# A tail of its own for the last two blocks of a state-space attention layer, in one program of four layers

### What is the reference?

```python
x_text = layernorm(tokens)
topv, topi = top_k(Q @ K.T / sqrt(32), 32)              # each head keeps its 32 largest scores
attn = zeros_like(scores).at[..., topi].set(softmax(topv))
c_t = attn.mean(over heads) @ (x_vision @ Wv)
x = layernorm(x_text, g_norm_in, b_norm_in)
scale_in, shift_in = split(c_t @ W_film_in + b_film_in, 2)
x = x * (1.0 + mod_gate * scale_in) + mod_gate * shift_in
y = s4d(x, ...)                                         # a convolution over the 512 tokens of a batch, by rfft and irfft
scale_out, shift_out = split(c_t @ W_film_out + b_film_out, 2)
y = y * (1.0 + mod_gate * scale_out) + mod_gate * shift_out
xt = x_text + y
xt = xt + gelu(layernorm(xt, g_ffn, b_ffn) @ W1 + b1) @ W2 + b2
tokens = tokens + tanh(g_xattn[0]) * layernorm(xt, g_norm_out, b_norm_out)
```

### Which lines change?

The loop ends after the last tile's four rounds. What the last two blocks still need is written out behind it for each engine, in another order: GpSimd forms the last tile's probabilities before it modulates the tile before; TensorE takes the last inverse transform before block 2's feed-forward part. The last block has buffers and banks of its own (two large tables of the setup, no longer needed, lend the space; its four `up` products lie in four banks, its four hidden parts in four buffers). The norms of the two blocks are applied on VectorE, two of the four square roots are an iteration on VectorE (`root`) in place of ScalarE's, the second norm with the addition to the tokens is two instructions a tile on VectorE (`finish`) in place of a pass on ScalarE and two on GpSimd, and the last block's end is done in two halves of two tiles. One semaphore more (`z_laid`) is declared.

```diff
@@ -2015,7 +2015,7 @@
     CHUNK = DIM // 4
-    END = ROUNDS * TILES + 42
+    END = ROUNDS * TILES
     with ExitStack() as ctx:
@@ -2056,10 +2056,16 @@
         mag, cmag = angle, cang
+        over = coarse[:].rearrange("p d c -> p (d c)").rearrange("p (k n) -> p k n", k=4)
+        hidden_last = fine[:].rearrange("p d b -> p (d b)")[:, 0:4 * BLOCK].rearrange("p (k n) -> p k n", k=4)
+        znT_last = over[:, 2, :]
+        ms, half_ms = cang[:, 0, 0:J], cang[:, 1, 0:J]
+        bits, guess = two_n[:, 0:J], two_n[:, J:2 * J]
         rows = angle[0:COARSE].rearrange("p d b -> p (d b)")
...
         four = lambda v: v.rearrange("p (f d) -> p f d", f=FREQ)
+        yr_last, yi_last = four(over[:, 0, :]), four(over[:, 1, :])
         yr, yi, kern, kernT = four(room[:, 0, :]), four(room[:, 1, :]), room[:, 2, :], four(room[:, 3, :])
@@ -2125,7 +2131,9 @@
 
-        assert END > ROUNDS * J * BLOCKS + 40
+        turned_bank = lambda i: SCORES if i == TILES - 1 else FILM
+        film_bank = lambda i: SPILL if i == TILES - 1 else FILM
+        UP = (SCORES, SPILL, XC, XS)
 
@@ -2155,13 +2163,15 @@
                     pe.wait_ge(prob_done, i + 1)
-                    if i:
+                    if i == TILES - 1:
+                        pe.wait_ge(s_kept, TILES)
+                    elif i:
                         pe.wait_ge(f_kept, i)
...
                         for h in range(2):
-                            mm = pe.matmul(ps[0:CC, FILM, c * PART:(c + 1) * PART],
+                            mm = pe.matmul(ps[0:CC, turned_bank(i), c * PART:(c + 1) * PART],
                                            prob[:, i % 2, h * KEYS + c * CC:h * KEYS + (c + 1) * CC], m.ident[:],
@@ -2172,7 +2182,7 @@
                         r = CC + 1 - c
-                        mm = pe.matmul(ps[:, FILM, :], probT[0:r, i % 2, c, :], values[0:r, i // J * 2 + c, :],
+                        mm = pe.matmul(ps[:, film_bank(i), :], probT[0:r, i % 2, c, :], values[0:r, i // J * 2 + c, :],
                                        start=(c == 0), stop=(c == 1))
@@ -2190,23 +2200,25 @@
                 def backward(b, l):
+                    bank, real, imaginary = (XS, yr_last, yi_last) if b == LAST else (ACC, yr, yi)
                     if l == 0:
                         pe.wait_ge(yr_done, 2 * b + 2)
-                        if b:
+                        if b == 0:
+                            pe.wait_ge(kr_done, FREQ)
+                        elif b < LAST:
                             pe.wait_ge(y_kept, b)
-                        else:
-                            pe.wait_ge(kr_done, FREQ)
-                    for s, (table, part) in enumerate(((cos, yr), (sin, yi))):
+                    for s, (table, part) in enumerate(((cos, real), (sin, imaginary))):
                         for f in range(FREQ):
-                            mm = pe.matmul(ps[:, ACC, l * PART:(l + 1) * PART], table[:, f, l * PART:(l + 1) * PART], part[:, f, :],
+                            mm = pe.matmul(ps[:, bank, l * PART:(l + 1) * PART], table[:, f, l * PART:(l + 1) * PART], part[:, f, :],
                                            start=(s == 0 and f == 0), stop=(s == 1 and f == FREQ - 1))
...
                     pe.wait_ge(normed1, J * (b + 1))
+                    bank = XC if b == LAST else ODD
                     for j in range(J):
-                        mm = pe.transpose(ps[:, ODD, j * PART:(j + 1) * PART], zn[:, j, :], m.ident[:])
+                        mm = pe.transpose(ps[:, bank, j * PART:(j + 1) * PART], zn[:, j, :], m.ident[:])
                     mm.then_inc(z_turned, 1)
@@ -2233,6 +2245,21 @@
                         mm = pe.transpose(ps[:, EVEN, j * PART:(j + 1) * PART], y[:, j * PART:(j + 1) * PART], m.ident[:])
+                    mm.then_inc(y_turned, 1)
+
+                def up_last(c):
+                    if c == 0:
+                        pe.wait_ge(znT_kept, BLOCKS)
+                    pe.matmul(ps[:, UP[c], :], w1[:, c * PART:(c + 1) * PART], znT_last, start=True, stop=True).then_inc(h_ready, 1)
+
+                def down_last(c):
+                    pe.wait_ge(hid_ready, 4 * LAST + c + 1)
+                    pe.matmul(ps[:, FILM, :], w2[:, c, :], hidden_last[:, c, :], start=(c == 0), stop=(c == 3)).then_inc(a_ready, 1)
+
+                def turn_y_last(half):
+                    pe.wait_ge(y_kept, LAST + 1 + half)
+                    for j in (2 * half, 2 * half + 1):
+                        mm = pe.transpose(ps[:, (ODD, FILM)[half], j * PART:(j + 1) * PART], y[:, j * PART:(j + 1) * PART], m.ident[:])
                     mm.then_inc(y_turned, 1)
@@ -2313,7 +2340,7 @@
                         b = blocks_at(g, offset)
-                        if b is not None:
+                        if b is not None and (b < LAST - 1 or offset == 14):
                             backward(b, (offset - 14) * 2)
@@ -2333,6 +2360,35 @@
                         down(4 * b + 3)
+                turn_prob(TILES - 2)
+                film(TILES - 2)
+                turn_prob(TILES - 1)
+                film(TILES - 1)
+                forward(TILES - 2)
+                forward(TILES - 1)
+                backward(LAST - 1, 2)
+                backward(LAST - 1, 3)
+                for l in range(J):
+                    backward(LAST, l)
+                    if l == 2:
+                        turn_normed(LAST - 1)
+                n = 4 * (LAST - 1)
+                up(n)
+                up(n + 1)
+                down(n)
+                up(n + 2)
+                down(n + 1)
+                up(n + 3)
+                turn_normed(LAST)
+                down(n + 2)
+                down(n + 3)
+                for c in range(4):
+                    up_last(c)
+                turn_y(LAST - 1)
+                for c in range(4):
+                    down_last(c)
+                turn_y_last(0)
+                turn_y_last(1)
 
@@ -2368,7 +2424,7 @@
                     nc.scalar.activation(probT[0:CC, i % 2, :, :].rearrange("k c t -> k (c t)"),
-                                         ps[0:CC, FILM, 0:2 * PART], ACT.Copy).then_inc(t_kept, 1)
+                                         ps[0:CC, turned_bank(i), 0:2 * PART], ACT.Copy).then_inc(t_kept, 1)
 
@@ -2377,8 +2433,8 @@
                         act.wait_ge(z_done, b - 1)
-                    nc.scalar.activation(factor[:, i % 2, :], ps[:, FILM, 0:DIM], ACT.Copy, scale=m.ratio[:, i:i + 1])
-                    nc.scalar.activation(mod[:, b % 2, l, :], ps[:, FILM, DIM:], ACT.Copy).then_inc(f_kept, 1)
+                    nc.scalar.activation(factor[:, i % 2, :], ps[:, film_bank(i), 0:DIM], ACT.Copy, scale=m.ratio[:, i:i + 1])
+                    nc.scalar.activation(mod[:, b % 2, l, :], ps[:, film_bank(i), DIM:], ACT.Copy).then_inc(f_kept, 1)
 
@@ -2409,6 +2465,36 @@
                                          bias=m.col("b1")[:, c:c + 1]).then_inc(hid_ready, 1)
+
+                def keep_normed(b):
+                    act.wait_ge(z_turned, b + 1)
+                    if 0 < b < LAST:
+                        act.wait_ge(h_ready, 4 * b)
+                    nc.scalar.activation(znT_last if b == LAST else znT[:], ps[:, XC if b == LAST else ODD, :], ACT.Identity,
+                                         scale=m.col("ffn_g"), bias=m.col("ffn_b")).then_inc(znT_kept, 1)
+
+                def keep_y(b):
+                    act.wait_ge(a_ready, 4 * b + 4)
+                    if b:
+                        act.wait_ge(y_turned, b)
+                    nc.scalar.activation(y[:], ps[:, ACC, :], ACT.Identity, bias=m.col("b2")).then_inc(y_kept, 1)
+
+                def gelu_last(c):
+                    act.wait_ge(h_ready, 4 * LAST + c + 1)
+                    nc.scalar.activation(hidden_last[:, c, :], ps[:, UP[c], :], ACT.Gelu,
+                                         bias=m.col("b1")[:, c:c + 1]).then_inc(hid_ready, 1)
+
+                def keep_y_last(half):
+                    if half == 0:
+                        act.wait_ge(a_ready, 4 * BLOCKS)
+                        act.wait_ge(y_turned, LAST)
+                    cut = slice(half * 2 * PART, (half + 1) * 2 * PART)
+                    nc.scalar.activation(y[:, cut], ps[:, FILM, cut], ACT.Identity, bias=m.col("b2")).then_inc(y_kept, 1)
+
+                def deviation_last(half):
+                    act.wait_ge(mom2_done, BLOCKS + half)
+                    cut = slice(2 * half, 2 * half + 2)
+                    nc.scalar.activation(sd2[:, cut], mom2[:, cut, 1], ACT.Sqrt, bias=tiny[:]).then_inc(sd_done, 1)
 
@@ -2492,21 +2578,29 @@
                     if b is not None:
-                        act.wait_ge(z_turned, b + 1)
-                        if b:
-                            act.wait_ge(h_ready, 4 * b)
-                        nc.scalar.activation(znT[:], ps[:, ODD, :], ACT.Identity, scale=m.col("ffn_g"),
-                                             bias=m.col("ffn_b")).then_inc(znT_kept, 1)
```

(140 more changed lines are left out.)

### Where does the old version spend its time?

How to read it: one execution, slowest core, us unless ns; L and a number is a source line. 1 busy time by engine, 2 the same in 40 slices (tenths; PEclk the granted TensorE clock), 3 DMA queues, 4 the chain that set the end, 5 groups by cost and what they waited for, 6 DMA issues and landing times. The chain is left out here.

```text
span 1901.6 us, 27818 instructions
## 1 busy us (share of the span) xinstructions
PE 1678.1 (88%) x9298; PEld 1284.6 (68%) x9298; DVE 1237.3 (65%) x3477; ACT 849.2 (45%) x2028; POOL 323.8 (17%) x324
## 2 busy tenths in 40 slices
PE   5287885469889998999999999998999999989998
PEld 2175563447756664789986666665799999966554
DVE  6978742657655554457866766665788888855553
ACT  3755653235545443466554334223434333354453
POOL 4676652011010000034443000000000000010000
PEclk8588897589999999999999999998999999999999
DMA  3000000000199895000208547461000100021111
GB/s 108 1 13 1 1 1 1 16 29 1 24 203 151 156 151 143 1 6 2 48 29 210 122 87 145 86 129 41 23 1 2 24 1 1 1 85 43 41 39 39
DMA packets 58294, 104.91 MB, mean 55 GB/s; under 512 B 9375, under 2 KB 13447, under 8 KB 58152
## 3 DMA queue, kind: packets, MB, share of 16 engines
q1 hardware_dynamic: 57048, 101.89, 24.9%
q10 hardware_dynamic: 1104, 1.24, 0.3%
HBM read 100.68 MB, written 2.42 MB: 54 GB/s over the span
## 5 line engine op out<-in xcount | busy, mean ns | idle before, releaser
L765 PE MATMUL L_ffn_ps_acc<-L_ffn_hidden,L_ffn_down 128*128 128x512 f32 x640 | 325.8, 593 | 1.1 <-DVE L_ffn_hidden L902 0.4
L1290 ACT ACTIVATE L_xattn_prob<-L_xattn_ps_s,L_xattn_less 128x154 f32<-128x154 f32 (+1 forms) x384 | 195.4, 518 | 272.0 <-DVE L_xattn_less L1329 271.9
L1256 PE MATMUL L_xattn_ps_o<-L_xattn_values,L_xattn_probT 128*128 128x128 f32 (+1 forms) x1920 | 245.8, 275 | 0.5 <-DVE x_tokens L1377 0.5
L1256 PEld LDWEIGHTS L_xattn_ps_o<-L_xattn_values,L_xattn_probT 128*128 128x128 f32 (+1 forms) x1920 | 229.4, 192 | 0.8 <-issue 0.7
L1329 DVE TENSOR_REDUCE L_xattn_less<-L_xattn_ps_s 128x1 f32<-128x616 f32 (+1 forms) x192 | 153.4, 799 | 88.8 <-PE L_xattn_ps_s L263 86.7
L261 PE MATMUL L_ffn_ps_h<-L_ffn_x_high,L_ffn_up_high 128*128 128x512 f32 x224 | 152.7, 682 | 5.3 <-POOL L_ffn_up_low L693 5.3
L886 DVE TENSOR_TENSOR L_ffn_gated<-L_ffn_middle,L_ffn_ps_h 128x512 f32<-128x512 f32 x132 | 90.6, 686 | 96.5 <-PE L_ffn_ps_h L263 56.1
L261 PE MATMUL L_ffn_ps_h<-L_ffn_x_high_odd,L_ffn_up_high 128*128 128x512 f32 x224 | 152.3, 680 | 0.0
L902 DVE TENSOR_TENSOR L_ffn_hidden<-L_ffn_middle,L_ffn_share 128x512 f32<-128x512 f32 x128 | 88.9, 709 | 97.3 <-ACT L_ffn_middle L835 79.7
L828 ACT ACTIVATE L_ffn_middle<-L_ffn_ps_h 128x512 f32<-128x512 f32 x132 | 77.8, 598 | 164.8 <-PE L_ffn_ps_h L263 162.9
L765 PEld LDWEIGHTS L_ffn_ps_acc<-L_ffn_hidden,L_ffn_down 128*128 128x128 f32 x640 | 118.3, 189 | 32.1 <-issue 4.7
(11 more groups left out here) (502 smaller groups left out, 3630.8 us busy)
## 6 DMA issues: line engine op xcount, KB each, us to landing
L_ffn_share<-L_ffn_shares SPq DMA_DIRECT2D x64, 512.0 KB, 11.4
L_ffn_share_rest<-L_ffn_shares SPq DMA_DIRECT2D x64, 512.0 KB, 17.4
L_ffn_share<-L_ffn_shares SPq DMA_DIRECT2D x32, 256.0 KB, 3.7
L_ffn_up<-L_ffn_ups SPq DMA_DIRECT2D x14, 512.0 KB, 5.6
L_ffn_down<-L_ffn_downs SPq DMA_DIRECT2D x6, 512.0 KB, 10.7
L_ffn_down<-L_ffn_downs SPq DMA_DIRECT2D x8, 256.0 KB, 5.2
l_cos<-dft_cos SPq DMA_DIRECT2D x1, 1024.0 KB, 5.6
l_sin<-dft_sin SPq DMA_DIRECT2D x1, 1024.0 KB, 7.7
```

The source lines that it names most:

```text
L765: pe.matmul(ps_acc[:], down(c), hidden[:, n % HIDDEN, :], start=(c == 0), stop=(c == N - 1 and kind != "gelu")).then_inc(hid_used, 1)
L1256: mm = pe.matmul(ps_o[:, 0:DIM], probT[0:rows, n % 2, c, :], values[0:rows, base + c, :], start=(G == 1 or u == 0) and c == 0, stop=(G == ...
L1290: ins = nc.scalar.activation(out, scores, ACT.Exp, bias=less[:, n % 2, g:g + 1], accum_out=total[:, n % 2, g:g + 1])
```

### How fast was the old version?

| what | value |
|---|---|
| time before, median of 3 | 1904.01 us (1900.23 to 1904.76) |
| profiled execution, its own time | 1903.36 us |
| its span in the profile | 1901.6 us |
| TensorE busy | 1678.1 us, 88% of the span |
| VectorE busy | 1237.3 us, 65% |
| ScalarE busy | 849.2 us, 45% |
| GpSimd busy | 323.8 us, 17% |
| mean granted clock of TensorE | 0.943 |

### Did it help?

Faster: a run takes 0.78% less time than it did.

| | before | after |
|---|---|---|
| time, median | 1904.37 us (4 runs) | 1888.92 us (4 runs, 1885.26 to 1891.20) |
| ratio | | 0.9922, 95% interval 0.9900 to 0.9943 |
| span of the profiled execution | 1901.6 us | 1889.4 us |
| granted clock of TensorE, whole span | 0.943 | 0.947 |

What follows compares the result with a forecast made beforehand. The prediction took the tail of the first layer's attention to be bound by waits between engines, not any one engine. Gains of 15 and 3 us made 18, taken as 17 for waits overlooked: 1887 us, range 1881 to 1893.

Steps and rivals of the forecast that it cites:

- The last forward transform comes about 9 us earlier: Last tile's softmax on GpSimd: changing places with the previous tile's modulation moves the last forward transform's end from 283.2 to about 274.
- The last inverse transform 15 us earlier: Last inverse transform, now ahead of block 2's feed-forward: starts about 278, ends about 286 against 300.6, 15 us earlier.
- 3 us more from there to the end: From the inverse transform's end to the tail's end: 27 us before; now about 286 to about 310, 3 us more gain.
- The strongest way to no gain: TensorE's clock: some 20 us of tail work at the slow pace would eat the gain, about 1905 us; within 0.3% 0.04.

### Why was the prediction right?

The main cause of the 15.5 us (ratio 0.9922): TensorE takes the last block's inverse transform ahead of block 2's feed-forward part. With that one place put back, and all else of the change kept, the tail of the layer (from VectorE's last replacement of maxima, its last step in finding the largest scores, to the next norm) took 65.7 us instead of 50.9, against 67.8 before, and the kernel was 0.13% slower than before. What makes it worth more than the 8 us of the feed-forward part: behind the inverse transform this part costs nothing. With it there, the tail took 25.2 us from the end of that transform on; without it, 24.7 us, since TensorE then waited 6.36 us for the last block's first norm and ran the next four ups 2.4 us slower. And the inverse transform runs while block 2's first norm is formed. TensorE's waits in the tail fall from 15.2 to 3.4 us, and its clock stays up: the same number of matmuls kept it busy 5.1 us less. Not all of these 14.8 us need be the swap's. With the place put back, block 2's own last inverse groups still ran behind the last forward transform, and TensorE waited 4.63 us for block 2's norm, which it did not before. An order without that wait was not run.

Point by point:

- "The last forward transform comes about 9 us earlier", because GpSimd forms the last tile's probabilities ahead of the modulation of the tile before: it came 9.2 us earlier (22.6 to 13.4 us behind the last replacement of maxima). Right in size, but not worth 9 us by itself: with that order put back the tail grew by 5.7 us, and in the two kernels in which block 2's feed-forward part stood first, the early transform gave nothing (65.7 us with it, 65.8 without).
- "The last inverse transform 15 us earlier": it started 15.0 us earlier and ended 14.4 us earlier. Right.
- "3 us more from there to the end", with block 2's feed-forward part inside, own banks and VectorE's square roots: 2.5 us (27.7 to 25.2). VectorE was the last engine, as predicted: it was free of block 2 at 306.6 us, in a trace whose tail began 1.1 us later (about 305 was forecast), 1.9 us after the last block's transposes were done (304.7). A root of twelve steps took 2.4 us, the estimate: 290.12 to 292.51. Something is left here: block 2's result was ready at 296.8 us and TensorE turned it only at 299.33, behind the last ups; turned ahead of them, it could give back at most those 1.9 us, by an estimate from these rows. This was not tried by itself.
- The strongest way to no gain, a low clock of TensorE in the whole tail, did not come: 1.00 from 261.6 to 304.7 us. It was the kernel before that paid for it: the last block's first two ups took 3.78 us there (the prediction calls them four), in a stretch with a clock of 0.64, behind the wait of 6.8 us for the norm. The step of the prediction that reads the clock as a risk only, and not as part of what the change takes away, was the incomplete one: the last four ups took 3.60 us after, and 5.83 and 5.98 us in the two kernels with the old place of the inverse transform.
- The sum, 15 and 3 us, does not say what each part of the change is worth alone, and the parts depend on each other. All of the change without its order was worth 2.0 us of the tail and nothing in the time (ratio 1.0003, 0.9994 to 1.0013); the order without the rest 8.8 us of the tail (ratio 0.9970); both together 16.9. Own banks and the norms on VectorE (with the end in halves) are worth their 8.2 us only once the order puts two blocks' work side by side. With one pair of transform and feed-forward banks the blocks wait for each other (56.4 us). With the old norms (square roots and scaling on ScalarE, sums on GpSimd, the end undivided), the last block's square root waits on ScalarE for the GELUs of block 2 and for a table load of 1.28 us, and the last ups start later and slower (57.7 us).
- 18 was summed and 17 taken "for waits overlooked"; the tail gave 16.9 us, the time 15.5. The time is inside 1881 to 1893 us.

Open: in all seven changed kernels the time gained less than the tail did, by 0.7 to 4.4 us. In six of seven profiled executions the last replacement of maxima came 0.7 to 3.1 us later than before (260.54 us), and in the seventh 2.1 us earlier; the work ahead of it is nearly the same in all. The three latest, by 1.8 to 3.1 us, are the three with a granted clock of 0.88 from 100 to 200 us; the others, the kernel before among them, had 0.90 to 0.91 there. What sets that clock is not shown.

### What carries over to other kernels?

At the end of a pipeline, look for the waits of the engine that works in order, and ask what independent work stands behind them in its queue: here, without one swap of two parts, each of which fills a wait for a norm, nothing of the gain in time was left. Own buffers and faster side steps were worth 2.0 us of the tail in the old order and 8.2 us in the new one, so try them together and not one by one. Where the engine is TensorE, count the slow matmuls behind each wait too: the ups behind the waits of 4.6 to 6.8 us took 1.6 to 2.4 us longer here.

### What did the runs show of the hardware?

- GpSimd and VectorE held each other up when both added or subtracted two operands in SBUF. GpSimd's subtraction over 512 elements took 1.77 us beside VectorE's addition (which kept its 0.69 us), in each of the five changed kernels that put the two side by side, and 1.26 to 1.28 alone; in the kernel with the old banks and buffers back, VectorE's next addition took 0.92 us beside it, against 0.69. The Trainium skill ("SBUF — State Buffer", section "SBUF: two separate sides") says that the two share ports under "an exclusive lock, not a bandwidth split"; the traces agree in that each time the one that started later lost time. The split of the two sums still paid: 1.77 us side by side, 2.5 one after the other.
- The clock fell behind short waits as well, but not each time. Behind a wait of 1.98 us the first group of the last inverse transform took 1.98 us with the old banks and buffers back; behind a wait of 2.71 us it took 1.16 us in the kernel before with the new order alone, and 1.16 us behind 0.85 us with all of the change.
- In the profiled execution after, the lead of 15.8 us at the next norm (328.33 to 312.50) was 12.2 at the end. Some 3 of these us went in the second layer: from the start of its feed-forward weights' load to the third layer's first matmuls it took 402.4 us (371.1 to 773.5), against 399.5 before. Four of the other changed kernels took 399.1 to 399.3 us there; the kernels with the old banks and with the old norms took 404.7 and 401.8. Each part of the change stands in one of those four as well, so no part by itself explains it, and what does is not shown.
